# Three value tiles ahead of the queries and keys, a redistributed filling, paired scores and a ScalarE root at the end, in an eight-core graph-attention layer

## The chip, the cores and the metric

The kernel runs as one program on the 8 cores of one Trainium2 chip. Each core works on 8 of the 64 graphs, and no core talks to another. The metric is the device time of the slowest core, in microseconds (us); the time of a kernel is the median of several runs.

## What is computed

Each graph has 128 nodes with 512 features. A layer norm and a ReLU make h from x. Two attention layers with 8 heads of 64 follow, each masked by the graph's adjacency matrix (the first layer by its transpose), then a feed-forward block of width 2048, with a layer norm after each. The result is added to x. Cut to what matters:

```python
h   = relu(layernorm(x))
e   = attn(h@Wq.T+bq, h@Wk.T+bk, h@Wv.T+bv, mask=adj.T)      # layer 0
e   = layernorm(e + h)*g1 + b1                               # "edge" rows
n   = attn(h@Wq2.T+bq2, e@Wek.T+bek, e@Wev.T+bev, mask=adj)  # layer 1
n   = layernorm(h + n)*g2 + b2
f   = gelu(n@W1.T + c1) @ W2.T + c2
out = x + layernorm(n + f)*g3 + b3
```

## The kernel before, in words

**Groups, tiles and halves.** A core takes its 8 graphs in two groups of four (GB = 4). A projection of a group is computed in tiles of 128x512 outputs, in fp32 precision by three fp32r products: weight and activation are each split into a high and a low part, and hi*hi, hi*lo and lo*hi are added in one PSUM bank. With four slices of the 512 inputs, a tile is 12 matmuls; `half_tile` (line 973) issues six of them. A v or ev tile belongs to one graph; q, k, q2, ek and up tiles belong to all four graphs of a group at once.

**Weights.** SyncE (SP) loads x of group 0 first (four graphs, two into x_row, two into h_row), then w_v in quarters, then w_q, w_k, w_q2, w_ek and w_ev whole (lines 502 to 514). Three staging areas take turns, so w_q2 is loaded once w_v's low parts exist. (The profile leaves buffer numbers out: `proj_q<-in_w_q` at 15.22 us is w_q2 into proj_q2.) ScalarE (ACT) makes the high parts (`split_hi`), VectorE (DVE) and GpSimd (POOL) the low parts (`split_lo`); of w_v, DVE makes three high parts and all four low parts, POOL one high part (HI_BY, LO_BY, lines 56 to 59). ACT splits a later weight after certain tiles of the opening, by FIRST_SPLITS (line 71): w_k after the first q tile, w_q2 after the fourth, w_ek and w_ev after the second and third k tile.

**The opening (group 0).** DVE takes the statistics of the four graphs' rows, POOL makes mean and root factors, ACT applies them with a ReLU, TensorE (PE) transposes the rows, ACT copies the high part out (hT_hi), DVE subtracts for the low part (hT_lo). In DVE's program (lines 850 to 859) all four statistics come ahead of the first weight split and the first hT_lo. PE runs small "warm" matmuls between these steps (14, then 4 after each of the first three transposes), then one v tile, four q tiles and four k tiles (FIRST_TILES, line 74).

**The units.** A unit is half of a graph's heads in one layer; a layer of a group has 8 units. The order of all engines' work is one list of steps (`attention_steps`, line 89; each engine walks the list and does its own steps). Every second unit begins with the scores of a pair of units on PE (line 1039: eight matmuls over 64 rows, even heads from the lower half of the rows, odd heads from the upper one). For each unit DVE adds the mask, finds the maximum and subtracts it; ACT takes the exponential; PE transposes the weights (`pt`), ACT copies them out (`pt_evac`), PE multiplies them with the values (`av`); DVE divides (`norm`), POOL adds h (`add_h`). `pt` and `av` of unit u-1 stand in unit u's part of the list, and between them stand the "filling" halves of tiles that are needed later. In layer 0 these are v tiles 1 to 3 and the four q2 tiles (L0_TILES, line 72), 2, 1, 2, 1, 2, 1, 2, 1 halves in the eight units (L0_HALVES, line 82). This uses 12 of the 14 halves; the last two go to the bridge.

**The bridge** (lines 190 to 244) leads from layer 0 to layer 1. Its tiles are ev 0, 1, 2, ek 0 to 3, ev 3 (BRIDGE_TILES). The list calls for 1, 2, 2, 1, 3, 2, 2, 2 and 3 halves, 18 in all, and between them stand the last unit's `pt` and `av`, and the transposes ("turn") of the edge rows of graphs 1 to 3. Such a row needs both halves of its graph's attention, the layer norm on DVE and POOL, and an `apply` on ACT; after the turn ACT scales it (`turned`, four instructions) and DVE splits it (line 814 and 816). ev tile b needs edge row b; every ek tile needs all four. For group 0 the rows of group 1's h are transposed in between as well, and layer 1 starts when the last of those is split.

**The end.** After the feed-forward block, PE does the last four "down" slices graph by graph (`late_down`, 12 matmuls for each of four graphs). For each, DVE adds the residual (line 933), takes statistics (939, 946) and centres (954); POOL makes the reciprocal root from the variance by an addition and a power (658, 660). For graphs 0 and 1 ACT scales and POOL adds x (SHARED_OUTS, line 64); for 2 and 3 DVE does both in one instruction (962). Graph b-1's output step stands ahead of graph b's centring in DVE's order. SP stores the row.

Of the kernel before, what the change touches and what calls it, by code (L numbers as in the profile page):

```python
# [57 lines left out]
LO_BY = {"pool": [(1, 2), (1, 3)]}  # L58
# [5 lines left out]
SHARED_OUTS = tuple((GROUPS - 1, b) for b in range(GB - 2))  # L64
# [16 lines left out]
SCORE_ORDER = ((0, 0), (1, 0), (0, 1), (2, 0), (1, 1), (3, 0), (2, 1), (3, 1))  # L81
L0_HALVES = (2, 1, 2, 1, 2, 1, 2, 1)
# [6 lines left out]
def attention_steps(g):  # L89
# [38 lines left out]
    for u in range(UNITS):  # L128
# [3 lines left out]
        if u == 0:  # L132
            tiles(L0_TILES)
# [34 lines left out]
        half(L0_HALVES[v] if layer == 0 else 2 if last else L1_HALVES[v])  # L168
# [91 lines left out]
def ffn_steps():  # L260
# [72 lines left out]
def build(nc, x, adj_by_layer, w, cols, bias_rows, n2, w1, w2, ffn_cols, ffn_rows, out):  # L333
# [10 lines left out]
    with ctx:  # L344
# [155 lines left out]
        def _(sp):  # L500
# [4 lines left out]
            for i, kind in enumerate(W_ORDER):  # L505
# [77 lines left out]
        def _(pool):  # L583
            nc.gpsimd.memset(ident[:, :], 0.0).then_inc(s_ident0, 1)
            nc.gpsimd.memset(neg_half[:, :], -0.5).then_inc(s_ident0, 1)
            pool.wait_ge(s_ident0, 2)
# [30 lines left out]
            for step in steps:  # L617
# [31 lines left out]
                elif step[0] == "moments":  # L649
# [19 lines left out]
        def _(act):  # L669
# [33 lines left out]
            def evac(n):  # L703
# [11 lines left out]
                nc.scalar.activation(dst, ps_tile[n % 2][:, :], ACT.Identity, bias=bias).then_inc(s_evac[n % 2], 1)  # L715
# [4 lines left out]

            for b in range(GB):
# [8 lines left out]
            for n in range(len(FIRST_TILES)):  # L730
# [54 lines left out]

# [381 lines left out]
```

## Time and profile before

| | |
|---|---|
| three runs | 408.69, 409.53, 411.59 us; median 409.53 us |
| the profiled execution | 408.96 us; its span on the slowest core (core 2) 407.0 us, the other cores 405.2 to 406.3 us |
| busy on core 2 | PE 391.9 us (96%), DVE 246.1 (60%), ACT 172.4 (42%), POOL 104.8 (26%) |
| chain that ended last | PE 79%, DMA 7%, DVE 6%, ACT 3%, POOL 2% |

An engine's busy time is the sum of its instructions' spans, and matmul spans overlap. The chain that ended last is found by going back from the last instruction, at each step to whatever released it. The time between the 408.96 us of the execution and the 407.0 us of the span lies around the first and the last instruction. Times in the rows are counted from the span's start.

### The profile page before, as it was taken

Reading aid. Unit: us, or ns where it says so; the run is one execution under the profiler, and the core shown is the slowest. Engines: PE = TensorE matmul, PEld = TensorE weight load, DVE = VectorE, ACT = ScalarE, POOL = GpSimd, SP = SyncE. Lnnn points to the kernel's source line nnn. Section 1 sums busy time; section 2 is a strip of 40 time slices with the busy share of each in tenths; the row PEclk is TensorE's granted clock in tenths of the full one; section 3 lists DMA queues with packets and bytes.
Section 4 is the critical chain, followed back from the end, with each engine's and each line's share of the span. In section 5 each row is a group of like instructions: output and inputs, shape, how many; then the busy total and the mean of one; then the engine's idle time right before and its main releaser. Section 6 shows DMA issues by size and latency. Waiting matters only on the chain.

```text
span 407.0 us, 5866 instructions; the slowest of 8 cores (405.2 to 407.0 us)
## 1 busy us (share of the span) xinstructions
PE 391.9 (96%) x2132; PEld 328.1 (81%) x2132; DVE 246.1 (60%) x429; ACT 172.4 (42%) x306; POOL 104.8 (26%) x157
## 2 busy tenths in 40 slices
PE   7898999999999999999999999999999999999992
PEld 7686888878888888887888887788888888888881
DVE  3726888561566579965467875754972856313165
ACT  3447456635244557766735676432421011111110
POOL 4400033221023223231001233004940119800025
PEclk9999999999999999999999999999999999999997
DMA  8996000130003134261112412326100014000002
GB/s 205 237 256 233 2 27 28 27 103 0 2 26 101 56 105 104 82 185 48 53 52 77 130 54 77 119 64 186 48 1 0 27 52 129 2 0 2 0 0 104
DMA packets 18316, 30.55 MB, mean 75 GB/s; under 512 B 2032, under 2 KB 4080, under 8 KB 18288
## 3 DMA queue, kind: packets, MB, share of 16 engines
q1 hardware_dynamic: 18288, 30.18, 25.5%
q8 instruction: 17, 0.28, 0.3%
q14 instruction: 11, 0.09, 0.1%
HBM read 27.03 MB, written 3.15 MB: 74 GB/s over the span
## 4 chain that ended last, share of the span: by engine, by line
PE 79%; DMA 7%; DVE 6%; ACT 3%; POOL 2%; issue 1%; SPq 0%; POOLq 0%; DVEq 0%
PE bank L1001 45%; PE bank L1010 19%; PE bank L1067 6%; DMA proj_q<-in_w_q 4%; PE bank L1045 4%; PE bank L1054 4%; PE bank L970 2%; DMA h_row<-in_x 2%; ACT row L756 1%; DMA x_row<-in_ffn_w 1%; DVE w_v_lo L822 1%; POOL row L666 1%; ACT w_q_hi L701 1%; DVE peak L885 1%; DVE prob L887 1%
## 5 line engine op out<-in xcount | busy, mean ns | idle before, releaser
L632 POOL TENSOR_TENSOR row<-row,h_row 128x256 f32<-128x256 f32 x32 | 24.0, 749 | 129.2 <-DVE row L901 129.2
L783 ACT ACTIVATE proj_k<-bank,bias_up 128x512 f32<-128x512 f32 x24 | 16.6, 690 | 79.7 <-PE bank L1001 79.7
L1001 PE MATMUL bank<-hT_hi,w_q_hi 128*128 128x512 f32 x96 | 39.6, 413 | 0.7 <-DVE w_q_lo L822 0.4
L926 DVE CAST act_hi<-proj_k 128x512 fp32r<-128x512 f32 x24 | 15.0, 627 | 38.2 <-PE bank L1010 37.8
L1001 PE MATMUL bank<-hT_hi,w_q_lo 128*128 128x512 f32 x96 | 37.7, 393 | 0.0
L1001 PE MATMUL bank<-hT_lo,w_q_hi 128*128 128x512 f32 x96 | 37.4, 390 | 0.0
L750 ACT ACTIVATE prob<-prob 128x512 f32<-128x512 f32 x32 | 20.1, 629 | 32.3 <-DVE prob L887 32.3
L739 ACT ACTIVATE probT<-bank 128x512 f32<-128x512 f32 x32 | 19.1, 596 | 26.4 <-PE bank L1054 26.3
L882 DVE TENSOR_TENSOR prob<-bank,mask 128x512 f32<-128x512 f32 x32 | 21.9, 684 | 3.3 <-PE bank L1045 3.1
L658 POOL TENSOR_SCALAR var_out<-mv_out 128x1 f32<-128x1 f32 x8 | 5.1, 638 | 72.2 <-DVE mv_out L946 72.2
L887 DVE TENSOR_TENSOR prob<-prob,peak 128x512 f32<-128x512 f32 x32 | 22.4, 700 | 1.1
L928 DVE TENSOR_TENSOR act_lo<-proj_k,act_hi 128x512 fp32r<-128x512 f32 x24 | 22.4, 935 | 0.8
L885 DVE TENSOR_REDUCE peak<-prob 128x4 f32<-128x512 f32 x32 | 22.0, 686 | 1.1
L1001 PEld LDWEIGHTS bank<-hT_hi,w_q_hi 128*128 128x128 f32 x96 | 18.1, 188 | 5.2 <-POOL w_q_lo L606 1.2
L1001 PEld LDWEIGHTS bank<-hT_hi,w_q_lo 128*128 128x128 f32 x96 | 18.0, 188 | 4.1
L895 DVE RECIPROCAL recip<-bank 128x4 f32<-128x4 f32 x32 | 5.6, 174 | 25.7 <-PE bank L1067 25.6
L1001 PE MATMUL bank<-hT_hi,w_k_hi 128*128 128x512 f32 x48 | 19.5, 406 | 1.3 <-ACT proj_k L715 1.3
L1054 PE MATMUL bank<-ident,prob 128*128 128x128 f32 x128 | 20.2, 280 | 0.4 <-ACT prob L750 0.3
L1001 PEld LDWEIGHTS bank<-hT_lo,w_q_hi 128*128 128x128 f32 x96 | 18.1, 189 | 3.1
L1001 PE MATMUL bank<-hT_hi,w_k_lo 128*128 128x512 f32 x48 | 18.9, 393 | 0.0
L1001 PE MATMUL bank<-hT_lo,w_k_hi 128*128 128x512 f32 x48 | 18.7, 390 | 0.0
L1067 PEld LDWEIGHTS bank<-val_ev,probT 128*128 128x128 f32 x128 | 16.8, 191 | 1.3
(192 smaller groups left out, 1050.7 us busy)
## 6 DMA issues: line engine op xcount, KB each, us to landing
x_row<-in_ffn_w SPq DMA_DIRECT2D x32, 256.0 KB, 2.7
h_row<-in_x SPq DMA_DIRECT2D x18, 256.0 KB, 2.6
val_v<-in_x SPq DMA_DIRECT2D x8, 256.0 KB, 4.1
x_row<-in_x SPq DMA_DIRECT2D x6, 256.0 KB, 4.3
proj_q<-in_w_v SPq DMA_DIRECT2D x4, 256.0 KB, 7.0
proj_ek<-in_w_q SPq DMA_DIRECT2D x1, 1024.0 KB, 10.6
val_ev<-in_w_k SPq DMA_DIRECT2D x1, 1024.0 KB, 15.3
proj_q<-in_w_q SPq DMA_DIRECT2D x1, 1024.0 KB, 17.3
```

What stands on the lines that cost most here:

```text
L632: nc.gpsimd.tensor_tensor(dst, dst, parity_heads(h_row[b % 2][:, :], par), ALU.add).then_inc(s_add, 1)
L739: nc.scalar.activation(probT[:, :], ps_probT[:, :], ACT.Copy).then_inc(s_pt_evac, 1)
L750: nc.scalar.activation(prob[unit % 2][:, :], prob[unit % 2][:, :], ACT.Exp, scale=SCALE).then_inc(s_exp, 1)
L783: nc.scalar.activation(act_f(f), ps_tile[n % 2][:, :], ACT.Gelu, bias=bias_up[:, t:t + 1]).then_inc(s_gelu, 1)
L882: nc.vector.tensor_tensor(dst, src, mask[layer][:, v // 2, :].unsqueeze(1).broadcast_to([P, HU, P]), ALU.add).then_inc(s_masked, 1)
L885: nc.vector.tensor_reduce(peak[:, unit % 2, :], dst, AX.X, ALU.max).then_inc(s_peak, 1)
L887: nc.vector.tensor_tensor(dst, dst, peak[:, unit % 2, :].unsqueeze(2).broadcast_to([P, HU, P]), ALU.subtract).then_inc(s_shift, 1)
L928: nc.vector.tensor_tensor(lo, act_f(f), hi.bitcast(F32), ALU.subtract).then_inc(s_act, 1)
L1001: last = nc.tensor.matmul(ps_tile[n % 2][:, :], lhsT, rhs, start=(k == 0 and i == 0), stop=(k == KT - 1 and i == 2))
L1010: mm = nc.tensor.matmul(ps_down[b][:, :], a[:, b * P:(b + 1) * P], c[t], start=(start and i == 0), stop=(stop and i == 2))
L1054: last = nc.tensor.transpose(ps_probT[:, j * P:(j + 1) * P], prob[unit % 2][:, j * P:(j + 1) * P], ident[:, :])
L1067: last = nc.tensor.matmul(ps_av[par][:, j * HV:(j + 1) * HV], probT[:, j * P:(j + 1) * P], (val_ev if layer else val_v)[:, b, 2 * j + par, ...
```

## The change

- TILES of group 0 begin with three v tiles (OPEN_V = 3) in place of one. They are issued by quarters of the weight (`open_unit`: three matmuls for graph b and quarter k), in the order OPEN_UNITS; the transposes of graphs 2 and 3 stand between the first units. The third v tile takes the bank ps_av[0]. DVE moves all three out after the second low part of w_q.
- The four quarters of w_v are loaded from ACT's queue at the start, after a wait for two memsets of POOL; SP goes straight from x to w_q.
- The low part of w_v's fourth quarter moves from DVE to POOL; DVE's first weight split moves ahead of the statistics of graphs 2 and 3.
- L0_TILES and L0_HALVES get one entry per group. Group 0 has two v tiles fewer in layer 0 and 10 halves, in units 3, 0, 2, 1, 2, 0, 2, 0. Group 1 is unchanged.
- SCORE_ORDER takes even and odd heads in turn.
- For group 1's last layer norm ACT takes the root (Sqrt, a new function, with LN_EPS as its bias) and DVE the reciprocal ("invert"). Graph b's output step follows its own invert, and three graphs of four are scaled by ACT and added by POOL.

```diff
-LO_BY = {"pool": [(1, 2), (1, 3)]}
+LO_BY = {"pool": [(0, 3), (1, 2), (1, 3)]}
...
-SHARED_OUTS = tuple((GROUPS - 1, b) for b in range(GB - 2))
+SHARED_OUTS = tuple((GROUPS - 1, b) for b in range(GB - 1))
...
-FIRST_SPLITS = {1: 2, 4: 3, 6: 4, 7: 5}
-L0_TILES = (("v", 1), ("q2", 0), ("v", 2), ("q2", 1), ("v", 3), ("q2", 2), ("q2", 3))
+OPEN_V = 3
+FIRST_SPLITS = {OPEN_V: 2, OPEN_V + 3: 3, OPEN_V + 5: 4, OPEN_V + 6: 5}
+L0_TILES = ((("q2", 0), ("v", 3), ("q2", 1), ("q2", 2), ("q2", 3)),
+            (("v", 1), ("q2", 0), ("v", 2), ("q2", 1), ("v", 3), ("q2", 2), ("q2", 3)))
...
+OPEN_TILES = tuple(("v", b) for b in range(OPEN_V)) + FIRST_TILES[1:]
+OPEN_UNITS = ((0, 0), ("turn", 2), (0, 1), (1, 0), ("turn", 3), (1, 1), (0, 2), (1, 2), (0, 3), (1, 3),
+              ) + tuple((b, k) for b in range(2, OPEN_V) for k in range(KT))
...
-SCORE_ORDER = ((0, 0), (1, 0), (0, 1), (2, 0), (1, 1), (3, 0), (2, 1), (3, 1))
-L0_HALVES = (2, 1, 2, 1, 2, 1, 2, 1)
+SCORE_ORDER = tuple((j, par) for j in range(HU) for par in range(2))
+L0_HALVES = ((3, 0, 2, 1, 2, 0, 2, 0), (2, 1, 2, 1, 2, 1, 2, 1))
...
     for b in range(GB):
-        out.extend([("late_down", b), ("add_res", 1, b), ("stats", 1, b), ("moments", 1, b)])
-        if b:
-            out.append(("out", 1, b - 1))
-        out.append(("centre", 1, b))
-    out.append(("out", 1, GB - 1))
+        out.extend([("late_down", b), ("add_res", 1, b), ("stats", 1, b), ("moments", 1, b), ("centre", 1, b),
+                    ("invert", 1, b), ("out", 1, b)])
...
-                if i == 0:
-                    for k in range(KT):
-                        sp.dma_start(stage_of[kind][:, k, :], pieces[:, k, :]).then_inc(s_first[k], 16)
-                else:
+                if i > 0:
                     sp.dma_start(stage_of[kind], pieces).then_inc(s_stage[i % 3], 16)
...
+            act.wait_ge(s_ident0, 2)
+            first_pieces = w["v"].rearrange("(k p) n -> p k n", p=P)
+            for k in range(KT):
+                nc.scalar.dma_start(stage_of["v"][:, k, :], first_pieces[:, k, :]).then_inc(s_first[k], 16)
...
+                elif step[0] == "moments" and step[1] == 1:
+
+                    n = GB + step[2]
+                    act.wait_ge(s_mv_out, n + 1)
+                    if step[2] == 0:
+                        act.wait_ge(s_ident, 1)
+                    act.wait_ge(s_rstd_out, n - 1)
+                    nc.scalar.activation(std_out[:, n % 2:n % 2 + 1], mv_out[:, n % 2, 1:2], ACT.Sqrt,
+                                         bias=eps[:, :]).then_inc(s_std_out, 1)
...
-            for b in range(GB):
-                ln_x(b, b, s_xin if b < 2 else s_xfirst, 16, x_row if b < 2 else h_row)
+            ln_x(0, 0, s_xin, 16)
+            ln_x(1, 1, s_xin, 16)
             split_first(0)
+            ln_x(2, 2, s_xfirst, 16, h_row)
+            ln_x(3, 3, s_xfirst, 16, h_row)
+            turn_lo("h", 0, 0)
             split_first(1)
-            turn_lo("h", 0, 0)
+            turn_lo("h", 0, 1)
             split_first(2)
-            turn_lo("h", 0, 1)
             turn_lo("h", 0, 2)
-            split_first(3)
             turn_lo("h", 0, 3)
...
+                elif step[0] == "invert":
+
+                    g, b = step[1:]
+                    dve.wait_ge(s_std_out, b + 1)
+                    if b >= 2:
+                        dve.wait_ge(s_scaled, b - 1)
+                    nc.vector.reciprocal(rstd_out[:, b % 2:b % 2 + 1], std_out[:, b % 2:b % 2 + 1]).then_inc(s_rstd_out, 1)
...
+            def open_unit(b, k):
+
+                pe.wait_ge(s_turn_lo[("h", 0)], b + 1)
+                wait_lo(pe, 0, k)
+                for i, (a, c) in enumerate(((0, 0), (0, 1), (1, 0))):
+                    last = nc.tensor.matmul(tile_bank(b)[:, :], hT[a][:, k, b * P:(b + 1) * P], (w_hi, w_lo)[c]["v"][:, k, :],
+                                            start=(k == 0 and i == 0), stop=(k == KT - 1 and i == 2))
+                if k == KT - 1:
+                    last.then_inc(s_tile, 1)
...
-            for b in range(GB):
+            for b in range(2):
                 pe.wait_ge(s_relu, b + 1)
-                turn(("h", 0), b, (x_row if b < 2 else h_row)[b % 2])
-                if b < GB - 1:
-                    warm(WARM_BETWEEN)
-            for n in range(len(FIRST_TILES)):
+                turn(("h", 0), b, x_row[b])
+                warm(WARM_BETWEEN)
+            for b, k in OPEN_UNITS:
+                if b == "turn":
+                    pe.wait_ge(s_relu, k + 1)
+                    turn(("h", 0), k, h_row[k % 2])
+                else:
+                    open_unit(b, k)
+            for n in range(OPEN_V, len(OPEN_TILES)):
                 half_tile(n, 0)
                 half_tile(n, 1)
```

## Rows read from the trace of the kernel before

**Rows 1.** The page's first part: busy us, share of the span, instructions.
```profile
PE 391.9 (96%) x2132; PEld 328.1 (81%) x2132; DVE 246.1 (60%) x429; ACT 172.4 (42%) x306; POOL 104.8 (26%) x157
```

**Rows 2.** The chain that ended last, in order of time: start us, us, what.
```profile
2.10 6.44 DMA h_row<-in_x
...
15.22 17.31 DMA proj_q<-in_w_q
32.56 2.19 ACT w_q_hi L701 x4
...
35.37 5.73 PE bank L1001 x24
...
382.45 5.44 PE bank L1001 x24
```

**Rows 3.** The timeline of the opening on DVE: start us, us, instruction [idle before].
```profile
9.36 0.18 DVE L798 BATCH_NORM_AGGREGATE mv_x<-st_x 128x2 f32<-128x6 f32 x1
...
10.50 0.42 DVE L828 CAST w_v_hi<-proj_q 128x512 fp32r<-128x512 f32 x1
...
11.56 0.68 DVE L816 TENSOR_TENSOR hT_lo<-bank,hT_hi 128x512 fp32r<-128x512 f32 x1
```

**Rows 4.** The line that loads w_v: duration ns of the issues, and landings.
```profile
L512 SPq DMA_DIRECT2D proj_q<-in_w_v x4: 432/432/440, 2.6 to 4.0; - x4
...
DMA to landing us min/median/max: 6.7/7.0/7.2
```

**Rows 5.** Stretches of layer 0 and the bridge, group 0: us, busy (instructions), PEclk, DMA.
```profile
41.04:77.70 36.66, 36.66 (x251) 31.83 (x251) 29.35 (x58) 21.94 (x39) 10.25 (x22) 1.00 0.08 23
77.70:87.50 9.80, 9.73 (x56) 7.96 (x54) 4.93 (x11) 4.80 (x11) 2.21 (x4) 1.00 0.40 109
87.50:102.26 14.76, 14.76 (x69) 11.94 (x69) 4.80 (x9) 6.17 (x9) 2.11 (x6) 1.00 0.00 0
```

**Rows 6.** The timeline of units 0 to 2 of layer 0, group 0.
```profile
45.41 0.60 PE L1054 MATMUL bank<-ident,prob 128*128 128x128 f32 x4
...
46.05 0.60 ACT L739 ACTIVATE probT<-bank 128x512 f32<-128x512 f32 x1 [0.84 <-PE bank L1054]
...
48.17 1.26 PE L1045 MATMUL bank<-proj_k,proj_q 64*128 64x128 f32 x16
```

**Rows 7.** The timeline of the bridge of group 0.
```profile
78.54 0.61 PE L970 MATMUL bank<-ident,row 128*128 128x128 f32 x4
78.74 0.18 DVE L895 RECIPROCAL recip<-bank 128x4 f32<-128x4 f32 x1 [1.78 <-PE bank L1067]
...
81.55 0.69 DVE L816 TENSOR_TENSOR eT_lo<-proj_ek,eT_hi 128x512 fp32r<-128x512 f32 x1
...
84.01 0.66 PE L970 MATMUL bank<-ident,row 128*128 128x128 f32 x4
...
86.70 0.69 DVE L816 TENSOR_TENSOR eT_lo<-proj_ek,eT_hi 128x512 fp32r<-128x512 f32 x1
```

**Rows 8.** The timeline of the end on DVE.
```profile
392.70 0.75 DVE L954 SCALAR_TENSOR_TENSOR row<-row,mv_out,x_row 128x512 f32<-128x512 f32 x1
...
393.60 0.69 DVE L933 TENSOR_TENSOR row<-bank,row 128x512 f32<-128x512 f32 x1
...
400.66 0.18 DVE L946 BATCH_NORM_AGGREGATE mv_out<-st_out 128x2 f32<-128x6 f32 x1 [0.20 <-DVE st_out L939]
...
402.72 0.75 DVE L962 SCALAR_TENSOR_TENSOR row<-row,rstd_out,val_v 128x512 f32<-128x512 f32 x1 [0.52 <-DVE row L954]
```

**Rows 9.** The timeline of ACT at the start.
```profile
0.72 1.28 ACT L672 ACT_TABLE_LOAD   x1 [0.72 <-PEq L1157]
5.90 0.81 ACT L672 ACTIVATE x_row<-x_row,ln_next 128x512 f32<-128x512 f32 x1 [3.90 <-POOL ln_next L597]
```

**Rows 10.** Two stretches of the end: us, busy (instructions) by engine, PEclk, DMA.
```profile
398.60:401.20 2.60, 0.40 (x2) 0.00 (x0) 2.23 (x5) 0.00 (x0) 2.32 (x4) 1.00 0.27 101
401.30:407.00 5.70, 0.00 (x0) 0.00 (x0) 1.66 (x3) 0.00 (x0) 1.24 (x2) 0.50 0.38 139
```

More of the change, by code:

```diff
@@ L132, in attention_steps @@
         if u == 0:
-            tiles(L0_TILES)
+            tiles(L0_TILES[g])
         if u == LAYER_UNITS:
@@ L167, in attention_steps @@
             out.append(("ln_x", (u - 2) // 2))
-        half(L0_HALVES[v] if layer == 0 else 2 if last else L1_HALVES[v])
+        half(L0_HALVES[g][v] if layer == 0 else 2 if last else L1_HALVES[v])
         if last:
@@ L434, in build, with tile_bank @@
         ps_down = ps_scores + ps_av
+        def tile_bank(n):
+            return ps_av[n - 2] if 2 <= n < OPEN_V else ps_tile[n % 2]
         s_const, s_ident0, s_ident, s_ones = sem("s_const"), sem("s_ident0"), sem("s_ident"), sem("s_ones")
-        s_bias_ev = sem("s_bias_ev")
+        s_bias_ev, s_std_out = sem("s_bias_ev"), sem("s_std_out")
         s_first = [sem(f"s_first{k}") for k in range(KT)]
@@ L585, in _ @@
             nc.gpsimd.memset(neg_half[:, :], -0.5).then_inc(s_ident0, 1)
-            pool.wait_ge(s_ident0, 2)
+            nc.gpsimd.memset(eps[:, :], LN_EPS).then_inc(s_ident0, 1)
+            pool.wait_ge(s_ident0, 3)
             nc.gpsimd.affine_select(out=ident[:, :], in_=ident[:, :], compare_op=ALU.not_equal, fill=1.0,
@@ L648, in _ @@
                     nc.gpsimd.tensor_tensor(x_res[b], x_res[b], shift3[:, :], ALU.add).then_inc(s_xb, 1)
-                elif step[0] == "moments":
+                elif step[0] == "moments" and step[1] == 0:
                     g, b = step[1:]
@@ L714, in evac @@
                     bias = col[:, COL[kind], m:m + 1]
-                nc.scalar.activation(dst, ps_tile[n % 2][:, :], ACT.Identity, bias=bias).then_inc(s_evac[n % 2], 1)
+                nc.scalar.activation(dst, tile_bank(n)[:, :], ACT.Identity, bias=bias).then_inc(s_evac[n % 2], 1)
             def keep():
                 nc.scalar.activation(ln_cur[:, :, :], ln_next[:, :, :], ACT.Copy).then_inc(s_keep, 1)
+            act.wait_ge(s_ident0, 2)
+            first_pieces = w["v"].rearrange("(k p) n -> p k n", p=P)
+            for k in range(KT):
+                nc.scalar.dma_start(stage_of["v"][:, k, :], first_pieces[:, k, :]).then_inc(s_first[k], 16)
             for b in range(GB):
@@ L729, in _ @@
             act.wait_ge(s_const, 32)
-            for n in range(len(FIRST_TILES)):
+            for n in range(len(OPEN_TILES)):
                 evac(n)
@@ L849, in _ @@
             nc.vector.memset(val_v[:, :, :, HD:HV], 1.0).then_inc(s_ones, 1)
-            for b in range(GB):
-                ln_x(b, b, s_xin if b < 2 else s_xfirst, 16, x_row if b < 2 else h_row)
+            ln_x(0, 0, s_xin, 16)
+            ln_x(1, 1, s_xin, 16)
             split_first(0)
+            ln_x(2, 2, s_xfirst, 16, h_row)
+            ln_x(3, 3, s_xfirst, 16, h_row)
+            turn_lo("h", 0, 0)
             split_first(1)
-            turn_lo("h", 0, 0)
+            turn_lo("h", 0, 1)
             split_first(2)
-            turn_lo("h", 0, 1)
             turn_lo("h", 0, 2)
-            split_first(3)
             turn_lo("h", 0, 3)
-            for i, k in LO_BY["dve"][KT:]:
+            for i, k in LO_BY["dve"][KT - 1:]:
                 split_lo(i, k)
@@ L863, in _ @@
                     dve.wait_ge(s_const, 32)
-                    evac(TILE_NO[("v", 0, 0)])
+                    for b in range(OPEN_V):
+                        evac(TILE_NO[("v", 0, b)])
                 elif (i, k) == (3, 3):
@@ L1020, in _ @@
             warm(WARM_UPS)
-            for b in range(GB):
+            for b in range(2):
                 pe.wait_ge(s_relu, b + 1)
-                turn(("h", 0), b, (x_row if b < 2 else h_row)[b % 2])
-                if b < GB - 1:
-                    warm(WARM_BETWEEN)
-            for n in range(len(FIRST_TILES)):
+                turn(("h", 0), b, x_row[b])
[7 more added lines that the diff above has]
+            for n in range(OPEN_V, len(OPEN_TILES)):
                 half_tile(n, 0)
```

15 lines of the change are left out of this document (6 added, 9 removed).

## The prediction

> **What bounds the kernel now.** The first look is at the busy shares: PE 391.9 us of the span, 96%, no other engine above 60% [rows 1]. The second is at stretches of layer 0 and the bridge of group 0: PE is busy for all of 36.66 us, 9.73 of 9.80 and all of 14.76 [rows 5]. So a matmul taken out there shortens the time, until a chain over other engines ends later than PE's own work; DVE, with 29.35 of 36.66, is the next. The third is the chain of waits at both ends. At the start the fourth graph's x lands at 2.10 + 6.44 = 8.54 us, and near 35 us PE waits again: w_q2 lands at 32.53, ACT splits it until 34.75 with the first k tile's copy-out queued behind, and PE goes on at 35.37 [rows 2]. At the end DVE and POOL work through the last norm; the last output instruction begins at 402.72 [rows 8].
>
> **The opening.** No matmul of the computation is added or dropped. Two v tiles, 24 matmuls at 5.44/24 = 0.227 us [rows 2], 5.4 us, move from behind the first scores (41.04 us) to before them. The change gains if the opening grows by less than layer 0 and the bridge shrink.
>
> I count from L, the landing of the fourth x, since DVE has that graph's statistics ahead of the first hT_lo. Before, L = 8.54 and the statistics end at 9.54 [rows 2, 3]: L + 1.0. hT_lo takes 0.68 [rows 3]: the first v unit starts at L + 1.7. The second needs w_v's second quarter, a cast of 0.42 and a subtraction like hT_lo's: L + 2.8. Nothing later is late: eleven units of three matmuls (7.5) and one transpose (0.4) end at L + 10.7. The 96 matmuls of q and k take 21.8, with 0.2 for restarts: the scores start at L + 32.7. With L = 8.54 this is 41.2, 0.2 after today's 41.04, with 5.4 us of work done in advance. The wait at 35.37 goes because the third k tile is now due at L + 27.0 = 35.5; it comes back if w_q2 is later by more than that margin.
>
> L itself is not shown: w_v now starts beside x, about 1.5 us earlier than its issues at 2.6 to 4.0 [rows 4], and shares the transfer engines with it. One end is 8.5 (x unhindered), even 8.2 if some room is left; the other is today's landing of the last w_v quarter, 4.0 + 7.2 = 11.2 [rows 4]. I take 9.5, nearer to the first, as x starts ahead in its own queue: the scores start at 42.2, **+1.2 us** (ends -0.1 and +2.9). The Trainium skill, "DMA: Bandwidth & Descriptors", section "Queues, rings and completion order", says that each transfer engine goes round-robin between the queues that have work, a packet at a time, so a second queue takes bandwidth from the first. By that rule x would land with the last of w_v, and the term would be +2.9; it is rival A. No row of before shows it, as one queue did all the loading there.
>
> At no cost I set these. ACT issues four loads at 0.43 [rows 4], 1.7 us, and then loads its table, 1.28; from about 1.0 this ends near 4.0, and its first ReLU is due at 5.90 [rows 9]. The cover is the wait for x; without it the ReLUs, and all behind, would be later by up to 3. POOL's low part of w_v's last quarter is hidden by the seven v units ahead of its use. DVE's earlier first split stands in its wait for x. SP comes to w_q sooner, which nothing waits for. PE's missing warm matmuls stood in waits.
>
> **Layer 0 of group 0.** From the scores to the last unit's `av` PE took 36.66 [rows 5] with 15 halves, three of them in the bridge. Now there are 13: -2 x 1.36 = -2.7. But units 1, 5 and 7 have no half between `pt` and `av`: ACT's copy begins 0.64 after `pt` (46.05 against 45.41) and takes 0.60 [rows 6], so `av` can start 1.3 after `pt`, which occupies PE for 0.4. PE is in order, so the next scores and halves queue behind: three waits of 0.9, +2.7. In the bridge, ev tile 1 moves up by two halves and meets its edge row's split, about +0.4. Sum **+0.4**. Ends: -2.3 if the three waits cost nothing, +1.9 if DVE, with the same subtractions in a PE stretch without slack, makes units 2, 4 and 6 late by 0.5 too.
>
> **The bridge.** From that `av` to the first ek tile it was 9.80 us, 9.73 busy [rows 5]: the latencies were covered exactly. The two leftover halves that opened the bridge are gone, so every tile stands two halves earlier against the same chains. Edge row 2: its transpose starts at 78.54 and its split ends at 81.55 + 0.69 = 82.24, 3.7 later [rows 7]. PE has there the transpose, two of h (1.2 in all) and one half (1.4) before the half of ev 2 that needs it: a wait of 1.1. Edge row 3: transpose 84.01, split done at 87.39, ek at 87.50, 3.49 later [rows 5, 7]. Two halves of ev 2 covered this; now nothing does: a wait of 3.1. Sum after `av`: 0.84 + 3.7 + 2.75 (two halves) + 3.49 + about 0.1 = 10.9, **+1.1** (ends 0.3 and 1.6, by which of the two waits partly overlaps). From ek to layer 1 the ten halves and 14.76 stay, but the last transpose of group 1's h has one half behind it, not three, and its copy (like 0.60) and split (0.68) outlast it: **+0.3**. So 4 halves, 5.4 us, are gone, and the stretch takes 1.8 us more.
>
> **The scores.** Sixteen blocks of sixteen matmuls in 1.26 [rows 6], one every 0.07. The old order has two neighbours in the same half of the rows, the new one none. If each neighbour costs a step, 2 x 0.07 x 16 = 2.2 are gained; at the other end nothing is, and even heads end a step later for DVE, +1.0 over 14 blocks. No row shows it. I take 0.05 a block, **-0.8**.
>
> **The end.** The last output began 402.72 - 400.66 = 2.06 after its graph's last statistics instruction [rows 8], because POOL's addition and power came between. Now: 0.18, the centring 0.75 with the root beside it, a reciprocal like 0.18 [rows 7], and gaps of 0.16 make 1.27: -0.8. ACT's root has 0.75 of cover; even an instruction over 512 columns takes 0.60 [rows 6]. The reciprocal adds 0.2 to DVE's work per graph, of which 0.15 is slack (393.45 to 393.60) [rows 8]: three graphs, +0.2. Sum **-0.6**. The root needs a table load, 1.28 [rows 9]. At the start the load stood at 0.72, well before the ReLU's wait ended at 5.90, so it goes ahead of its instruction's wait; here it can run while PE does graph 0's twelve matmuls (2.7). The Trainium skill, "ScalarE: Activation LUTs", section "What ACT_TABLE_LOAD costs", adds a drain, about 2.66 in all; hidden too if the load goes ahead, but the same page, in its part on the table-load gate, puts a load right before its ACTIVATE. The row agrees on the 1.28; a drain it can't show, as ACT waits behind the load anyway. By row prices, a load behind the wait makes graph 0's reciprocal 0.7 late, which stays to the end: +0.1 instead of -0.6; with the page's 2.66 it would be +1.5. I take the row.
>
> **The sum** on the profiled execution's 408.96: +1.2 + 0.4 + 1.1 + 0.3 - 0.8 - 0.6 = +1.6, or 410.6. The median of the runs, 409.53, is 0.57 above that execution; so **411.1 us**. A measurement of this kernel tells about 1%, 4.1 us, from no change.
>
> **Rivals.**
> A. The transfers share evenly: L = 11.2, 1.7 more, 412.8. For: two queues with work at once, and x and w_v together held the first 11.2 us. Against: x starts first.
> B. PE's clock falls in the new wait before the first ek tile. At the end it was granted 1.00 until 401.20, some 2.2 us after the last matmul, and 0.50, the 1.2 GHz level, from 401.30 [rows 10]. The wait is 3.1, and the rival decides from where that wait passes 2.2. Price: at half rate one tile of twelve matmuls takes 2.7 more, 413.8. Against: PEclk is 1.00 in every stretch of layer 0 and the bridge [rows 5], but none had such a wait.
> C. PE's work still sets layer 0: the three waits cost nothing (-2.7), L = 8.5 (-1.0), the scores give 0.5 more: 411.1 - 4.2 = 406.9. For: PE 36.66 of 36.66. Against: ACT's 0.60 lies between every `pt` and `av`.
> D. As C, and the edge chains end earlier with layer 0, so that half of the bridge's 4.2 us of waits goes: 404.8.
>
> **How the numbers follow.** Forecast 0.45, with a range of its own from 409.0 to 412.7; A 0.13, B 0.20, C 0.15, D 0.07. The range from 406.8 to 414.2 leaves out D and the far part of B. Faster by over 1% (below 405.4): D and a little of C, 0.08. Slower (above 413.6): half of B and the far end of A, 0.13. Within 1%: 0.79.
>
> **What would show it.** In the new profile: the fourth x landing (8.5 or 11); first v unit 1.7 after it; no wait near the third k tile; first scores near 42; PE waits of 0.9 before `av` in units 1, 5 and 7; waits of about 1.1 and 3.1 in the bridge, the latter between the fourth edge transpose and the first ek matmul; PEclk there; score blocks under 1.26; root beside centring, the output 1.3 after the last statistics. The prediction is wrong if first scores come before 40.5, or if layer 0 and bridge together take under 60 us (now 61.22).

## The result and the profile after

Four runs of the changed kernel took 415.79 to 415.92 us, median 415.87; beside them the kernel before took 409.46 (408.69 to 411.59). The ratio is 1.0157, with a 95% interval from 1.0138 to 1.0176: slower by 6.4 us, where 411.1 was forecast and the range ended at 414.2. In some executions the cores of one die run at a lower clock (0.82 on cores 0 to 3 in one of e9_act, 462.77 us); times and ratios leave these out. The profiled execution took 415.87 us; its slowest core is core 5 with 414.1 us, the others have 410.7 to 413.1.

The page's first part, beside [rows 1]: PE is busy 3.5 us longer with eight recorded matmuls fewer.

```profile
PE 395.4 (95%) x2124; PEld 328.1 (79%) x2124; DVE 250.0 (60%) x431; ACT 175.4 (42%) x312; POOL 103.4 (25%) x152
```

So the loss isn't only waiting. I cut both spans at the same events, read from the timelines of the two slowest cores (starts of score blocks, of the last `av` of layer 0, of the first ek matmul, and the end of the last matmul). The forecast's -0.8 for the scores is spread over the four stretches that hold score blocks.

| stretch, us | before, core 2 | after, core 5 | difference | forecast |
|---|---|---|---|---|
| start to first scores | 41.04 | 43.99 | +2.95 | +1.2 |
| group 0, layer 0 to the last `av` | 36.66 | 36.59 | -0.07 | +0.2 |
| to the first ek matmul | 9.80 | 10.89 | +1.09 | +1.1 |
| to layer 1 | 14.76 | 17.67 (core 0: 14.86) | +2.91 | +0.3 |
| group 0, layer 1 | 39.24 | 38.73 | -0.51 | -0.2 |
| group 1, layer 0 | 63.01 | 62.69 | -0.32 | -0.2 |
| group 1, layer 1, and feed-forward | 194.50 | 197.26 | +2.76 | -0.2 |
| after the last matmul | 7.99 | 6.25 | -1.74 | -0.6 |
| sum | 407.0 | 414.1 | +7.1 | +1.6 |

**The opening.** The timeline of core 5, beside [rows 3]:

```profile
8.84 0.69 DVE L810 BATCH_NORM_STATS2 st_x<-h_row 128x6 f32<-128x512 f32 x1
...
11.17 0.69 DVE L810 BATCH_NORM_STATS2 st_x<-h_row 128x6 f32<-128x512 f32 x1 [1.36 <-DMA h_row<-in_x]
...
12.07 0.66 DVE L830 TENSOR_TENSOR hT_lo<-bank,hT_hi 128x512 fp32r<-128x512 f32 x1
...
12.78 0.51 PE L1034 MATMUL bank<-w_v_hi,hT_hi 128*128 128x512 f32 x1 [0.60 <-DVE hT_lo L830]
```

DVE waits 1.36 us for the fourth x: L is 11.17, not 9.5 (9.8 to 11.2 over the cores). The first v unit follows 1.6 later (forecast 1.7) and the first scores 32.8 later (forecast 32.7).

**Layer 0.** Between `pt` and `av` of a unit without filling, beside [rows 6]: 50.77 - 49.48 = 1.29, forecast 1.3. A block of scores now takes 1.16, not 1.26.

```profile
49.48 0.60 PE L1092 MATMUL bank<-ident,prob 128*128 128x128 f32 x4
50.12 0.60 ACT L744 ACTIVATE probT<-bank 128x512 f32<-128x512 f32 x1 [1.11 <-PE bank L1092]
...
50.77 1.11 PE L1105 MATMUL bank<-val_v,probT 128*128 128x65 f32 x8 [0.69 <-ACT probT L744]
51.80 1.16 PE L1083 MATMUL bank<-proj_k,proj_q 64*128 64x128 f32 x16
```

**The bridge.** The stretches of core 5 (columns as in [rows 5]), then the last of core 0:

```profile
43.99:80.58 36.59, 34.36 (x240) 29.05 (x240) 28.73 (x57) 22.00 (x39) 11.06 (x22) 1.00 0.09 23
80.58:91.47 10.89, 7.12 (x43) 5.79 (x42) 4.89 (x10) 3.83 (x9) 2.21 (x4) 0.97 0.39 98
91.47:109.14 17.67, 17.65 (x69) 13.99 (x69) 4.25 (x8) 7.07 (x11) 2.11 (x6) 0.83 0.00 0
```

```profile
90.71:105.57 14.86, 14.84 (x68) 11.94 (x69) 4.25 (x8) 7.04 (x11) 2.12 (x6) 1.00 0.00 0
```

The granted clock, never under 1.00 here before, is 0.83 on core 5 and 1.00 on core 0. PE's timeline on core 5, and the granted clock (last column but two) in stretches of core 5 and of core 7:

```profile
88.04 0.60 PE L993 MATMUL bank<-ident,row 128*128 128x128 f32 x4
91.47 0.76 PE L1024 MATMUL bank<-eT_hi,w_ek_hi 128*128 128x512 f32 x1 [2.83 <-issue]
92.03 0.63 PE L1024 MATMUL bank<-eT_lo,w_ek_hi 128*128 128x512 f32 x1
```

```profile
88.70:90.70 2.00, 0.00 (x0) 0.00 (x0) 0.68 (x3) 1.48 (x4) 0.00 (x0) 1.00 0.00 0
90.80:97.50 6.70, 6.03 (x14) 4.79 (x15) 0.57 (x1) 0.54 (x1) 0.00 (x0) 0.50 0.00 0
```

```profile
91.26:92.50 1.24, 1.24 (x6) 1.02 (x7) 0.00 (x0) 0.00 (x0) 0.00 (x0) 1.00 0.00 0
92.60:95.90 3.30, 3.30 (x10) 2.56 (x9) 0.00 (x0) 0.23 (x1) 0.00 (x0) 0.50 0.00 0
```

From the fourth edge transpose to the first ek matmul it is 3.43 us (forecast 3.49), and ek's matmuls then run at 0.63 us each in place of 0.39: the clock is at 0.50, the 1.2 GHz level, until 97.6. Every core has the same 2.83 of wait; five of eight lost clock, four of them 1.6 us and core 5 2.8, and three (0, 1 and 6) none. Only on core 5 did the clock fall inside the wait; on the other four (core 7 is shown) it fell 0.4 to 1.3 us after ek had begun.

**The feed-forward stretch.** Two up matmuls of the changed kernel, twelve apart in its program:

```profile
390.77 0.40 PE L1024 MATMUL bank<-nT_b_hi,w_q_hi 128*128 128x512 f32 x1
...
393.57 0.40 PE L1024 MATMUL bank<-nT_b_hi,w_q_hi 128*128 128x512 f32 x1
```

That is 2.80/12 = 0.233 us a step, where [rows 2] gave 0.227, at a granted clock of 1.00 and with no wait between; the stretch is longer than before on all eight cores (197.2 to 198.2 us, 194.5 to 195.1 before).

**The end**, beside [rows 8] (two rows of ACT, then DVE):

```profile
397.27 1.28 ACT L798 ACT_TABLE_LOAD   x1
401.33 0.30 ACT L798 ACTIVATE std_out<-mv_out,eps 128x1 f32<-128x1 f32 x1 [2.78 <-DVE mv_out L962]
...
409.48 0.18 DVE L962 BATCH_NORM_AGGREGATE mv_out<-st_out 128x2 f32<-128x6 f32 x1 [0.20 <-DVE st_out L955]
...
410.42 0.15 DVE L978 RECIPROCAL rstd_out<-std_out 128x1 f32<-128x1 f32 x1
410.66 0.75 DVE L985 SCALAR_TENSOR_TENSOR row<-row,rstd_out,val_v 128x512 f32<-128x512 f32 x1
```

The output begins 1.18 after the last statistics (forecast 1.27). The table load runs ahead of its instruction's wait and is done 2.8 us before the root.

### The profile page after: what moved, and what is told of

It reads as the page before. It is cut to its first block and busy times, and to the rows that moved or that the text cites. A ratio compares the mean times of both kernels' runs of the same rounds, so it can differ in the third digit from the quotient of the medians.

```text
span 414.1 us, 5861 instructions; the slowest of 8 cores (410.7 to 414.1 us)
## 1 busy us (share of the span) xinstructions
PE 395.4 (95%) x2124; PEld 328.1 (79%) x2124; DVE 250.0 (60%) x431; ACT 175.4 (42%) x312; POOL 103.4 (25%) x152
## 5 line engine op out<-in xcount | busy, mean ns | idle before, releaser
L1024 PE MATMUL bank<-hT_hi,w_q_hi 128*128 128x512 f32 x96 | 39.2, 408 | 0.0
L942 DVE CAST act_hi<-proj_k 128x512 fp32r<-128x512 f32 x24 | 16.7, 697 | 37.1 <-PE bank L1043 36.6
L1105 PEld LDWEIGHTS bank<-val_v,probT 128*128 128x128 f32 x128 | 16.5, 191 | 3.8 <-ACT probT L744 2.8
L1105 PE MATMUL bank<-val_v,probT 128*128 128x65 f32 x128 | 16.3, 270 | 2.1 <-ACT probT L744 2.1
```

Source lines behind the costliest of these rows:

```text
L942: nc.vector.tensor_copy(hi, act_f(f)).then_inc(s_act_hi, 1)
L1024: last = nc.tensor.matmul(ps_tile[n % 2][:, :], lhsT, rhs, start=(k == 0 and i == 0), stop=(k == KT - 1 and i == 2))
L1105: last = nc.tensor.matmul(ps_av[par][:, j * HV:(j + 1) * HV], probT[:, j * P:(j + 1) * P], (val_ev if layer else val_v)[:, b, 2 * j + par, ...
```

## The experiments

Ratios are to the kernel before, on the same chip, with 95% intervals; the changed kernel's is 1.0157. Four questions: the longer steps, the clock, the opening, and what the rest is worth.

**Longer steps (e1_pads, e2_addr, e9_act, e10_nT).** The change allocates two small tiles ahead of others. In the compiled program this moves act, w2_end and nT_b (LINE-aligned to 128 bytes) by 128 bytes, from the upper to the lower half of a 256-byte line; the six weights and hT, allocated earlier, stay in the upper half.

```diff
-        neg_half = sb("neg_half", [P, 1])
+        neg_half, pad1, pad2 = sb("neg_half", [P, 1]), sb("pad1", [P, 1]), sb("pad2", [P, 2])
```

> The kernel before with two unused tiles (one and two columns) allocated where the change allocates eps and std_out, so that every buffer behind them, the feed-forward block's act, w2_end and nT_b too, lies 128 bytes further; nothing else differs. Theory P (the slower matmuls of the feed-forward stretch come from where its operands lie): the mean step between its matmuls goes from 227 ns to 231 to 234 ns, the down steps from 5.44 us to 5.5 to 5.6, and the time rises by 2.0 to 3.2 us, with the stretch up to group 1's layer 1 unchanged. Rival Q (they come from the changed program, its pace or its new instructions, or from the chip of that day): 5.44 us a step and no change of the time, within 0.5 us.

Measured: ratio 1.0070 (1.0047 to 1.0093), as theory P has it. The last stretch up to the last matmul is 198.0 us in the mean of the cores, 194.8 before: +3.2; the two stretches of 39.24 and 63.01 stay within 0.1. Two groups of 318 to 398 us, by form (busy us, mean ns of one; both 389 before):

```profile
L1001 PE MATMUL bank<-nT_b_hi,w_q_hi 128*128 128x512 f32 x24 | 9.5, 395 | 0.0
...
L1010 PE MATMUL bank<-w_ek_hi,act_hi 128*128 128x512 f32 x16 | 6.3, 394 | 0.0
```

The reverse, in the changed kernel:

```diff
-        neg_half, eps, std_out = sb("neg_half", [P, 1]), sb("eps", [P, 1]), sb("std_out", [P, 2])
+        neg_half = sb("neg_half", [P, 1])
...
+        root = sb("root", [P, 3])
+        eps, std_out = root[:, 0:1], root[:, 1:3]
```

> The changed kernel with eps and std_out in one small tile behind rstd_out, which leaves every other buffer at its address of before; nothing else differs. Theory P: steps of 5.44 us in the feed-forward block and 2.0 to 3.2 us less than the changed kernel, so about 413 us. Rival Q: steps stay at 5.5 to 5.6 us and the time at about 415.9.

Measured: ratio 1.0077 (1.0061 to 1.0093), 413.22 us; the stretch is back at 194.2 to 195.6. Which buffers carry it: a 128-byte pad ahead of act_hi and another behind act_lo (e9_act), or one ahead of nT_b (e10_nT).

```diff
+        pad1 = sb("pad1", [P, 32], F32, ctx, LINE)
         act_hi = [sb(f"act_hi{i}", [P, R], F32R, ctx, LINE) for i in range(2)]
         act_lo = [sb(f"act_lo{i}", [P, R], F32R, ctx, LINE) for i in range(2)]
+        pad2 = sb("pad2", [P, 32], F32, ctx, LINE)
```

> The kernel before with only act_hi and act_lo moved by 128 bytes; w2_end, nT_b and the weights stay where they are modulo 256. Theory P (a matmul step is longer when its two operands lie in unlike halves of a 256-byte line, and only then): every down matmul of the feed-forward stretch, those with w2_end too, comes 231 to 234 ns after the one before it in place of 227, and the up matmuls stay at 227. Rival P2 (a buffer that starts on a multiple of 256 bytes is slow by itself, or the whole shift is needed): the downs with w2_end, or all, stay at 227.

```diff
+        pad1 = sb("pad1", [P, 32], F32, ctx, LINE)
         nT_b = [sb(f"nT_b_{part}", [P, KT, R], F32R, ctx, LINE) for part in ("hi", "lo")]
```

> The kernel before with only nT_b (and shift3 behind it) moved by 128 bytes. Theory P: the up matmuls of group 1, which read nT_b, take 231 to 234 ns a step; the ups of group 0, which read hT, and all downs stay at 227. Rival P2: no change anywhere, or a change in both.

One time counts for each, so there is no interval: 412.61 us, with 197.1 in the mean of the last stretch (+2.4), and 411.04 us, with 196.2 (+1.4).

By form over the same 318 to 398 us, e9_act and then e10_nT:

```profile
L1003 PE MATMUL bank<-nT_b_hi,w_q_hi 128*128 128x512 f32 x24 | 9.4, 393 | 0.0
L1012 PE MATMUL bank<-w_ev_hi,act_hi 128*128 128x512 f32 x16 | 6.3, 396 | 0.0
```

```profile
L1002 PE MATMUL bank<-nT_b_hi,w_q_hi 128*128 128x512 f32 x24 | 9.5, 394 | 0.0
...
L1011 PE MATMUL bank<-w_ek_hi,act_hi 128*128 128x512 f32 x16 | 6.2, 390 | 0.0
```

Mean steps from start to start on each slowest core, 240 to 408 us, in ns; U and L are the halves of a 256-byte line in which the two operands start:

| kernel | down, weight and act | down, w2_end and act | late down, w2_end and hT | up, weight and nT_b |
|---|---|---|---|---|
| before | U U 227.4 | U U 227.3 | U U 227.2 | U U 226.7 |
| after | U L 232.9 | L L 228.5 | L U 232.4 | U L 233.3 |
| e9_act | U L 232.8 | U L 233.0 | U U 227.6 | U U 229.4 |
| e10_nT | U U 228.0 | U U 228.0 | U U 228.3 | U L 233.0 |

Every unlike pair of the table takes 232 to 233, every like pair 227 to 229. Behind e9_act's two pads w2_end and nT_b move by 256 bytes and so keep their half: the late downs, with w2_end, stay at 227.6. One part missed: the ups there, with nT_b, were to stay at 227 and take 229.4. The ups of group 0 (weight and hT, both U, neither moved) do the like: 227.4 before, 229.6 in the changed kernel, 229.9 in e9_act, 227.6 in e10_nT. Why like pairs lose 2 where the downs are slowed is left open.

**The clock (e4_warm).** Fourteen small matmuls (two records each) fill the wait before the first ek tile.

```diff
             out.append(("turn", "edge", g, 3))
+            if first:
+                out.append(("warm",))
```

> The changed kernel with 14 small matmuls that compute nothing needed, behind the transpose of the fourth edge row of group 0, in the wait before the first ek tile. Theory B (PE's clock falls to 0.50 in that wait and costs up to 2.8 us on the slowest core): the granted clock stays 1.00 through the bridge on every core, matmuls of the first ek tile 0.39 us each instead of 0.63, the slowest core 2 to 3 us shorter, time 413 to 414. Rival B2 (the slowest core is slow for another reason, as the clock is granted per core and the others lose only 1.4): less than 1 us, and all cores within 1 us of what they were.

The rows are of PE's timeline and of a stretch, core 5:

```profile
88.02 3.29 PE L1053 MATMUL bank<-ident 128*128 128x128 f32 x28
91.06 0.48 PE L1026 MATMUL bank<-eT_hi,w_ek_hi 128*128 128x512 f32 x1
```

```profile
91.06:105.93 14.87, 14.86 (x72) 11.96 (x70) 4.25 (x8) 7.04 (x11) 2.10 (x6) 1.00 0.00 0
```

The first scores to layer 1 take 62.4 us on all eight cores (62.3 to 65.1 in the changed kernel): B's price is 1.5 to 2.7 on the cores that paid it. The time missed its expectation: the ratio falls only to 1.0128 (1.0112 to 1.0144), about 1.2 us. Core 5, again the slowest, was 2.3 us longer in the last stretch in this execution. PE's waits there sum to 3.0 us (0.9 in the changed kernel), and the longest is this one:

```profile
224.93 0.63 ACT L779 ACTIVATE w_q_hi<-x_row 128x512 fp32r<-128x512 f32 x1 [2.89 <-DMA x_row<-in_ffn_w]
225.46 0.58 ACT L746 ACTIVATE probT<-bank 128x512 f32<-128x512 f32 x1
226.09 1.11 PE L1107 MATMUL bank<-val_ev,probT 128*128 128x65 f32 x8 [1.25 <-ACT probT L746]
```

ACT's copy for `av` stood behind its split of a feed-forward weight that landed late. Cores 4 and 7 have the same wait with 1.3 and 1.1 us, core 0 has none. Why the weight came late is not shown.

**Where the cover went (e6_two_left).** On e2_addr, group 0's layer 0 gets eight halves, so two q2 halves are left for the bridge as before.

```diff
-L0_HALVES = ((3, 0, 2, 1, 2, 0, 2, 0), (2, 1, 2, 1, 2, 1, 2, 1))
+L0_HALVES = ((2, 0, 1, 1, 2, 0, 2, 0), (2, 1, 2, 1, 2, 1, 2, 1))
```

> The changed kernel at the old addresses, with 2, 0, 1, 1, 2, 0, 2, 0 halves in the units of group 0's layer 0 in place of 3, 0, 2, 1, 2, 0, 2, 0, so that two q2 halves are left for the bridge, as in the kernel before. Theory H (the change spent in layer 0, where other engines set the pace of these units, the two halves that the bridge needed as cover): the wait before the first ek tile falls from 2.8 to under 1.5 us, the clock stays up, and the stretch from the first scores to layer 1 goes from 62.4 to 64.0 us in e2_addr to 58 to 60; time 408.5 to 409.5. Rival H2 (the two halves only move: layer 0 is as much shorter as the bridge gets longer): 61.5 to 62.5 us on every core, the clock's 1.5 us gone, time 411 to 412.

Its stretches on core 2, columns as above:

```profile
43.90:77.50 33.60, 31.48 (x226) 26.67 (x226) 27.96 (x56) 22.04 (x39) 11.02 (x22) 1.00 0.10 25
77.50:87.61 10.11, 10.02 (x57) 8.17 (x56) 4.95 (x11) 4.81 (x11) 2.23 (x4) 1.00 0.43 105
87.61:102.39 14.78, 14.78 (x70) 11.94 (x70) 4.79 (x9) 6.17 (x9) 2.12 (x6) 1.00 0.00 0
```

58.5 us on every core, against 62.4 to 64.0 in e2_addr; PE is busy 10.02 of 10.11 in the bridge again. The ratio is 0.9927 (0.9907 to 0.9947): layer 0 is 3.0 us shorter for two halves of 1.36 less, the bridge 0.8 shorter in spite of two more, and no core loses clock in it. The time, 407.86 us, is below the expected 408.5 to 409.5.

**The opening (e12_act_queue, e3_wv_sp, e5_sp_stats, e7_all, e11_wq_late, e13_warm_open).** First the queue alone, in the kernel before:

```diff
-                if i == 0:
-                    for k in range(KT):
-                        sp.dma_start(stage_of[kind][:, k, :], pieces[:, k, :]).then_inc(s_first[k], 16)
-                else:
+                if i > 0:
...
+            act.wait_ge(s_ident0, 2)
+            first_pieces = w["v"].rearrange("(k p) n -> p k n", p=P)
+            for k in range(KT):
+                nc.scalar.dma_start(stage_of["v"][:, k, :], first_pieces[:, k, :]).then_inc(s_first[k], 16)
```

> The kernel before with one part of the change alone: the four loads of w_v go out from ScalarE's queue at the start. Theory A (a load that starts beside x takes transfer time from it): the fourth statistics start at 10 to 11.2 us on most cores in place of 7.1 to 9.1, the first scores 1 to 2.5 us later (39.2 to 41.0 before), time 1 to 2.5 us up, ratio 1.003 to 1.006. Rival (w_v sooner pays for x later, or w_q2's landing near 32.5 sets the scores anyway): scores within 0.7 us of before, ratio within 0.002 of 1.

Measured: the fourth statistics start at 10.1 to 10.7 us on all cores (7.1 to 9.1 before) and the first scores at 40.9 to 41.6 (39.2 to 41.0 before), yet the ratio is 1.0005 (0.9989 to 1.0021). Theory A's delay is there; its price on the time is not, since the slowest core had 41.04 already. Now the same edit undone in the changed kernel (w_v back in SP's loop, the four loads taken out of ACT's program):

> The changed kernel with the four quarters of w_v back on SP's queue, behind x. Theory A (w_v beside x delays the fourth x from 8.5 to 11.1 us, and the opening follows it one for one): the fourth x lands near 8.5, the first scores start 2.0 to 2.6 us sooner, near 41.3 to 42, and the time is 413.3 to 414. Rival A2 (w_v's own landing then sets the opening): the fourth x is early but the second v unit waits for a quarter of w_v that lands near 10 or 11, and the first scores come less than 1 us sooner, time over 415.

Measured: ratio 1.0224 (1.0201 to 1.0247), a miss of both: the fourth statistics start at 10.4 to 14.9. DVE on core 6:

```profile
5.57 0.18 DVE L811 BATCH_NORM_AGGREGATE mv_x<-st_x 128x2 f32<-128x6 f32 x1
12.92 0.43 DVE L841 CAST w_v_hi<-proj_q 128x512 fp32r<-128x512 f32 x1 [7.17 <-DMA proj_q<-in_w_v]
13.38 0.69 DVE L835 TENSOR_TENSOR w_v_lo<-proj_q,w_v_hi 128x512 fp32r<-128x512 f32 x1
13.99 0.69 DVE L809 BATCH_NORM_STATS2 st_x<-h_row 128x6 f32<-128x512 f32 x1
```

DVE's first split stands ahead of the statistics of graphs 2 and 3, and hands them w_v's landing of 12.9. So e5_sp_stats also puts these two ahead of the split, on e2_addr.

```diff
-            split_first(0)
             ln_x(2, 2, s_xfirst, 16, h_row)
             ln_x(3, 3, s_xfirst, 16, h_row)
+            split_first(0)
```

> The changed kernel at the old addresses (as e2_addr), with w_v's loads behind x on SP's queue and, other than in e3_wv_sp, the statistics of graphs 2 and 3 ahead of DVE's first weight split, as in the kernel before. Theory A (two causes in a row: a w_v load beside x delays the fourth x; with w_v behind x it was the split ahead of the statistics that handed w_v's landing on to them): the fourth statistics start near 8 us on most cores, the first scores 1 to 2 us sooner than in e2_addr (43 to 44.5 there), near 42, and the time is 411.5 to 412.5. Rival A2 (three early v tiles need all of w_v so early that its landing sets the opening, wherever it is queued): first scores no sooner than 43 and the time at 413 or above.

Measured: fourth statistics at 7.5 to 9.0, first scores at 41.9 to 44.9, ratio 1.0082 (1.0047 to 1.0117), like e2_addr's (first scores 43.1 to 44.5), as rival A2 has it for the time. L is back, but the first split, now ahead of the first hT_lo, waits for w_v: on core 3, the slowest, the statistics start at 8.6, the split at 10.7 behind a wait of 1.1 for w_v, and the first v unit at 12.5. e7_all is e5_sp_stats with e6_two_left's L0_HALVES.

> e5_sp_stats and e6_two_left together. If both causes act by themselves the gains add: first scores near 42, 58 to 60 us from there to layer 1, time 406.5 to 408.5. If one hides the other: no better than the better of the two.

Measured: ratio 0.9959 (0.9928 to 0.9989), 410.01 us, no better than e6_two_left alone: the gains do not add. First scores at 41.7 to 43.5 on six cores, 45.6 and 48.0 on two. On core 7 a row of DVE, and a stretch (columns as above):

```profile
12.82 0.43 DVE L843 CAST w_v_hi<-proj_q 128x512 fp32r<-128x512 f32 x1 [3.43 <-DMA proj_q<-in_w_v]
```

```profile
14.60:26.00 11.40, 11.38 (x44) 9.24 (x45) 7.28 (x11) 3.37 (x7) 4.82 (x4) 0.78 0.90 283
```

w_v's first quarter is late on this core (its split starts at 8.6 on core 0), PE waits 4.5 us for the first v unit, and the clock falls in that wait too. Two more tries, a wait in SP for w_v before w_q is issued, and 16 more small matmuls ahead of the v units of e7_all:

```diff
                         sp.dma_start(stage_of[kind][:, k, :], pieces[:, k, :]).then_inc(s_first[k], 16)
+                    for k in range(KT):
+                        sp.wait_ge(s_first[k], 16)
```

> e7_all with one wait more: SP issues w_q and what follows only when the four quarters of w_v have landed. If the late first quarter of w_v on the slowest core of e7_all (12.8 us there, 8.6 on others) comes from the loads that SP starts behind it, it now lands before 10 on every core, the first scores come at 41.5 to 42.5 on all, and the time is 404 to 406.5. Rival: x and w_v alone hold the transfers until then (all eight cores load at once), the quarter stays as late on some core, or w_q is now late for the first q tile: 408 or more.

```diff
+            warm(16)
             for b, k in OPEN_UNITS:
```

> e7_all with 16 more small matmuls, computing nothing needed, behind the two first transposes and ahead of the v units. In e7_all the first v unit of core 7 waits 4.5 us for w_v's first quarter, and the clock is 0.50 for 6.8 us behind that wait; on core 5 for 3.4 us behind a wait of 2.3. If the clock is a cause of its own: no 0.50 in the opening on cores whose wait is up to some 4 us, the slowest core's opening 1.4 to 2.8 us shorter for the same landing, first scores at most 45.5, and the time 407 to 409 in place of 410; still above e8_pairs_root's 406.8, as the late landing stays. Rival (the landing is all of it): first scores as late as in e7_all at like landings, time 409.5 to 411.

e11_wq_late: ratio 0.9938 (0.9919 to 0.9957), 407.89 us, between its two expectations; first scores still at 41.4 to 45.9, with 10.33 for the first split and a lowered clock on the slowest core. e13_warm_open: 408.1 and 408.5 us in two runs, no interval. In its profile no core has a late quarter (splits at 7.9 to 9.7) and the small matmuls themselves hold PE until 13.1 to 14.2, so it doesn't tell the landing from the clock.

**The rest alone (e8_pairs_root).** The kernel before with the paired scores, the new end (all lines of the change that serve it) and the addresses of before.

```diff
-SCORE_ORDER = ((0, 0), (1, 0), (0, 1), (2, 0), (1, 1), (3, 0), (2, 1), (3, 1))
+SCORE_ORDER = tuple((j, par) for j in range(HU) for par in range(2))
...
-SHARED_OUTS = tuple((GROUPS - 1, b) for b in range(GB - 2))
+SHARED_OUTS = tuple((GROUPS - 1, b) for b in range(GB - 1))
...
+        out.extend([("late_down", b), ("add_res", 1, b), ("stats", 1, b), ("moments", 1, b), ("centre", 1, b),
+                    ("invert", 1, b), ("out", 1, b)])
...
+        root = sb("root", [P, 3])
+        eps, std_out = root[:, 0:1], root[:, 1:3]
```

> The kernel before with two parts of the change alone: the paired order of the scores and the new end (ScalarE's root, DVE's reciprocal, three shared outputs), eps and std_out placed so that all other buffers keep their addresses. By the traces so far: 39.24 to about 38.75 and 63.02 to about 62.7 us for the two layers from group 0's layer 1 on, 0.1 in layer 0, and the end from the last matmul 7.95 to 6.3: 2.3 to 2.7 us less than the kernel before, ratio 0.994. Rival: the gains at the end were won only because PE ran late there, ratio 0.998 to 1.001.

Measured: ratio 0.9902 (0.9879 to 0.9926), 406.81 us, the fastest of all. Layer 0 and bridge of group 0 take 60.8 (61.2 before), the next two stretches 38.78 and 62.71, the end 6.3 to 6.5: 0.4 + 0.5 + 0.3 + 1.6 = 2.8 less by its stretches. That is somewhat over the expected 2.3 to 2.7; the times differ by more, 3.6 us between the medians (410.36 beside it), and 0.994 lies outside the interval. What the rest is, is not shown. e6_two_left has these parts and the early v tiles besides, and 407.86 us: from the first scores to layer 1 it is 2.7 us shorter than the kernel before, but the first scores come at 43.1 to 44.9 in place of 39.2 to 41.0. So even with the bridge mended the early tiles show no gain of their own.

## Why the prediction was wrong

**The opening: the step "I take 9.5" failed.** The formula behind it held within 0.1 (L + 32.8), and the wait at w_q2 is gone. But L was 11.17, the far end of the bounds, "today's landing of the last w_v quarter": rival A, +1.75 over the forecast. I let x keep its lead because it starts first; e12_act_queue shows the queue alone moving the fourth statistics to 10.1 to 10.7. Giving x its lead back did not help the slowest core: in e5_sp_stats L is 7.5 to 9.0, but with w_v split behind the statistics the first scores come 33.8 to 36.3 after it. The rule of the Trainium skill, "DMA: Bandwidth & Descriptors", section "Queues, rings and completion order", that transfer engines go round-robin between queues with work, gave +2.9, and the trace agrees: +2.95 on the slowest core.

**The bridge: the waits were right, rival B's chance was not.** 10.89 us to the first ek matmul (forecast 10.9), 0.94 and 2.83 of waits (forecast 1.1 and 3.1). Against B I had only that no stretch had shown a lower clock, and said myself that none had held such a wait. It came on five cores, and 2.91 in place of 0.3 on the slowest; e4_warm shows that the wait is its cause. B's own condition, a wait over 2.2, failed as well: it held on all eight cores, and three kept the clock. Its 2.2 came from one core; on the eight cores of the kernel before the clock fell 2.0 to 5.3 us after the last matmul, on three of them (2, 4 and 6) within 2.83. Core 4, columns as above:

```profile
397.73:399.70 1.97, 0.00 (x0) 0.00 (x0) 1.70 (x4) 0.00 (x0) 1.79 (x2) 1.00 0.35 133
399.80:405.00 5.20, 0.00 (x0) 0.00 (x0) 1.88 (x3) 0.00 (x0) 1.47 (x2) 0.50 0.41 153
```

So some of eight cores were likely to lose it, and the time needs only one: 0.20 was far too little. (The same wait cost seven cores of eight in e2_addr and four in e5_sp_stats.)

**Layer 0 and the last h transposes:** -0.07 for +0.2, and +0.10 on core 0 for +0.3. Both are right within 0.3, the first in part by luck. PE's idle time in layer 0 is 2.2 us (36.59 - 34.36) where 3.1 was forecast: the three waits before `av` sum to 2.1, not 2.7, and the 0.4 for ev tile 1 hardly shows. PE's busy time fell by 2.3, not by the 2.9 of two halves and the scores. The two misses offset each other.

**The feed-forward stretch had no term at all.** The forecast counted instructions and waits and gave the two new tiles nothing. Moving others' addresses cost 2.76 (e1_pads +3.2 alone, e2_addr takes it back). Of the forecast's misses this is the largest (2.95 with the scores' -0.2), and no rival had it.

**Scores and end: right in kind, too small.** The scores gave -0.07 - 0.51 - 0.32 with layer 0, and in e8_pairs_root 0.3 to 0.5 a stretch where 0.2 stood. At the end the output's start did what was forecast (-0.88 for -0.8); another 0.86 came after it: from the last output's end to the end of the span 414.08 - 411.41 = 2.67 us, 407.0 - 403.47 = 3.53 before. It is the last store's landing. In both kernels one of the last four stores takes some 3 us from issue to landing in place of 2 (min/median/max of the line's eight stores, before and after):

```profile
DMA to landing us min/median/max: 2.0/2.0/3.0
DMA to landing us min/median/max: 2.0/2.1/3.0
```

Before, it is the last one on every core (2.9 to 3.0); in the changed kernel it is the third (2.7 to 3.1), and the last takes 2.0 to 2.2. Why one store takes longer is not shown, and no term stood for it: as far as the forecast goes, this 0.86 is luck.

The Trainium skill, "ScalarE: Activation LUTs", section "What ACT_TABLE_LOAD costs", adds a drain to the load, for 2.66 us a switch; the row shows 1.28 beginning 0.01 us after the Gelu ahead of it, and the load went ahead of the wait. A load without idle time on either side, in group 1's layer 1 on core 5, settles it: from the end of the `apply` (250.79) to the next ACTIVATE the switch takes 1.31 us, so the measurement differs from the page.

```profile
249.98 0.81 ACT L761 ACTIVATE row<-row,ln_row 128x512 f32<-128x512 f32 x1
250.81 1.28 ACT L784 ACT_TABLE_LOAD   x1
252.10 0.63 ACT L784 ACTIVATE proj_k<-proj_k 128x512 f32<-128x512 f32 x1
```

**The sum.** 410.6 + 1.75 (L) + 2.6 (clock) + 2.95 (addresses) - 1.15 (end) - 0.7 (layer 0 and scores) = 416.05, against 415.87 for the profiled execution. It closes because the terms are the table's differences on two cores; it is no second proof of them. Each of the first three alone would have stayed in the range; the forecast allowed one at a time.

## What to carry to other kernels

A matmul-bound kernel pays for where operands lie: place a new small tile where it moves no large one (in e2_addr behind rstd_out), and compare the step between matmuls before and after any change that allocates. Work moved ahead of a chain of other engines must leave that chain's cover in place, since the wait it opens can cost the clock as well as itself; here two halves decided between 1.0077 and 0.9927. On eight cores ask what the slowest core does: e12_act_queue made the first scores 1.7 us later in the mean of the cores, and e5_sp_stats 0.7 sooner than e2_addr, and neither moved the time beyond its interval.

## What the hardware showed unexpectedly

- A matmul step of 227 ns takes 232 to 233 when its two operands start in unlike halves of a 256-byte line, and 227 to 229 when they start in like ones (the table of steps; shifts by 128 and 256 bytes were tried).
- The same wait of 2.83 us cost the clock on five cores of eight and not on three; on four of the five the clock fell only after matmuls had begun again.
- With one queue, w_v's first quarter was split from 8.6 us on one core and from 12.8 on another of the same execution (e7_all).
- One store of the last four takes 2.9 to 3.0 us to land where the others take 2.0 to 2.3 (before, all cores); which one it is changed with the end of the program.
